# A decoder layer on 8 cores: transposes with a mask product in place of turning products, distances in PSUM, values directly behind their own unit

## Chip, cores and metric

The kernel runs on the 8 cores of one Trainium2 chip. Two cores share a batch element, each with two of its four blocks of 128 rows. There is no exchange between cores. The metric is the device time of the slowest core in microseconds. The engines of a core are TensorE (PE in the profile), VectorE (DVE), ScalarE (ACT), GpSimd (POOL) and SyncE (SP), each with its own queue worked off in order; they wait for each other on semaphores.

## The reference

The input x has 4 batch elements of 512 rows with 128 features, and there is a context of 77 rows for each. Three pre-norm blocks follow each other, each added to x:

```
x = x + attn(LN(x))          # 16 heads of 8 features
    s = relu(q k^T) * (1 + e^v) / (1 + e^(v - w |i-j|)),  causal: -inf above the diagonal
    softmax(s / sqrt(8)) v, then Wo + bo
x = x + cross(LN(x), ctx)    # one head of 128: softmax(q k^T / sqrt(128)) v, then Wo + bo
x = x + ffn(LN(x))
    flat = x (here already LN(x)); xn = LN(flat) * scale + bias
    a = xn attn_w^T + attn_b + flat
    h = gelu(a w1[e] + b1[e]);  eo = h w2[e] + b2[e]      # expert e by row block
    gelu(eo next_w^T + next_b)
```

Everything is in 32-bit floats.

## The kernel before

**Tiles.** A row block has 128 rows. A core owns two query blocks of one batch element: A is block 0 or 1, B block 3 or 2. With the causal mask A needs fewer keys than B, and in this split all cores do the same work. Five blocks are loaded, by the roles A, Y, Z, B and X. Their rows are normalized, turned by TensorE and projected to queries, keys and values.

**Gates.** The factor that depends on the distance |i-j| and on the head is a sigmoid, computed once for each of 16 heads over 4 blocks of distances: sixteen ScalarE instructions of 128 x 512 (line L425), written to `gate`. The distances stand in `dist`; GpSimd makes three blocks of them by iota and VectorE the fourth (L600). GpSimd then closes the diagonal block of each pair of gates by a select (L307).

**Steps and units.** The attention runs in 24 steps: 8 A steps with two heads of two blocks each (512 columns), 16 B steps with one head of three blocks (384 columns). Two A steps or four B steps are a unit of four heads; there are 8 units, u = 0 to 3 for A and 4 to 7 for B. For each unit TensorE computes the scores (`scores`, L902) into banks 0 to 3. For each step VectorE multiplies by the gate and takes the row maximum (L657 for A, L663 for B), then clips at 0 and subtracts the maximum (`shift`, L673 and L677) into one of 8 buffers `zbuf`. TensorE turns each 128 x 128 block of it (`turn_step`, L916) into bank 4 or 5, by a product of the block with the identity; a product in 32-bit floats shows as two instructions, a transpose as one. ScalarE takes the exponential from there (L524, L529) into `probT`. GpSimd sets the entries above the diagonal to 0 (`mask`, L381). TensorE multiplies by the values (`values`, L937), which also gives the sum of each row in a ninth column; the result, which stands turned, is copied by ScalarE (`o_copy`, L477), turned back by transposes (`turn_context`, L944) and saved (`ctx_save`).

**Order.** Each engine's order is written out by hand in a loop over the units. On TensorE, in round u: scores(u+1), values(u-1), the first half of the turns of unit u, turn_context(u-1), the second half. Between them stand side jobs: the products of the context (L856, L857), and the jobs "keys", "values" (L860 to L868) and two "weights" jobs (L885) that multiply w2 and next_w ahead of time for both experts. In rounds 4 to 6 stand A's stages behind the attention, as far as the first product of its expert (`up`, L1001), which comes before values(7). scores(u+1) waits until the gated scores of unit u have been read out of banks 0 to 3.

**Tail.** After values(7) come turn_context(7) and B's stages one by one: context, its turn, the output projection (L970, L972), statistics, xnorm and its turn (L975) and copy, the product with the keys of the context (L978), softmax, turn (L981), product (L984), statistics, normalization, turn (L987), xattn (L993, L995), up, Gelu and next (L1006, L1010), Gelu, sum, output. A's last product and Gelu stand between them. The bias b1 is brought into PSUM by a product of 4 rows (`bias_rows`, L953). `keep_warm` (L819) issues products of the identity with itself that nothing reads: 16 at the start, some before the first units, two in round 0, and 11 in the tail, a few ahead of each of several stages.

**Loads** stand on SyncE's queue (rows, side, row_sb, w2T, w1) and ScalarE's (head_in, wproj).

Of the kernel before, what the change touches and what calls it, by code (L numbers as in the profile page):

```python
# [16 lines left out]
ALU = mybir.AluOpType  # L17
# [3 lines left out]
BF16 = mybir.dt.bfloat16  # L21
# [4 lines left out]


# [20 lines left out]
COLS = ("bv", "bq", "ln_scale", "ln_bias", "attn_b", "b2A", "b2B")  # L48


def decoder_program(nc, rows, proj, head_cols, side_in, row_in, w1_in, w2T_in, out, CL, H):
# [36 lines left out]
    def halves_of(u):  # L88
# [4 lines left out]
    TURN_BANK, K_BANK, Q_BANK, V_BANK = (6, 7), 4, 5, (6, 7)  # L93
# [7 lines left out]
    JOBS = ("keys", "values", "weights0", "weights1")  # L101
# [3 lines left out]
    B_TAIL_BANK = {"context_turn": 2, "attn_out": 3, "xnorm_turn": 2, "xscore": 3, "xprob_turn": 2, "xout": 4,  # L105
                   "fnorm_turn": 2, "xattn": 5, "up": None, "next": 3}
    A_TAIL_BANK = {"up": None, "next": O_BANK}
    UP_BANKS = ((TAIL_BANK, TAIL_BANK), (1, 0))

    WARM = {"start": 16, "turn": 4, "masked": 2, "unit": 2}  # L110
    WARM_BEFORE = {"xscore": (O_BANK, 1), "xprob_turn": (O_BANK, 1), "xout": (O_BANK, 2), "fnorm_turn": (5, 3),
                   "xattn": (5, 2), "up": (4, 2)}

    with ExitStack() as ctx:
# [28 lines left out]
        dist = sb("dist", [P, GATE_COLS])  # L143
# [5 lines left out]
        max_za = sb("max_za", [P, H])  # L149
# [18 lines left out]
        b2_cols = side[:, len(MATS) * D + COLS.index("b2A"):len(MATS) * D + COLS.index("b2B") + 1]  # L168
        ctxT = side[:, len(MATS) * D + len(COLS):]
        row_sb = sb("row_sb", [FC, 2 * P + FC * P + 2 * P])  # L170
        b1_rows = [row_sb[:, t * P:(t + 1) * P] for t in range(2)]
        chunk_sel = row_sb[:, 2 * P:2 * P + FC * P]
        next_b, xattn_b = (row_sb[0:1, (2 + FC + k) * P:(3 + FC + k) * P] for k in range(2))
        w1 = sb("w1", [P, 2 * FF])
        w2T = sb("w2T", [P, 2 * FF])

        kpT = sb("kpT", [P, CL])
# [6 lines left out]
        out_b = sb("out_b", [2, D])  # L184
        w2n = sb("w2n", [P, 2, FC * D])
# [9 lines left out]
        xnorm = sb("xnorm", [P, 2, D])  # L195
        xnormT = sb("xnormT", [P, 2, P])
# [10 lines left out]
        hid = sb("hid", [P, 2, FF])  # L207
        act_out = sb("act_out", [P, 2, D])
# [7 lines left out]
        dist_near, dist_ready, v_opened, rows_masked, gate_open, gate_ready = (  # L216
# [28 lines left out]
        def up_half(t, k):  # L245
            half = slice(k * FF // 2, (k + 1) * FF // 2)
            return half, bank[:, UP_BANKS[t][k], half]

# [887 lines left out]
```

## Time and profile before

| | |
|---|---|
| median of 3 runs | 85.39 us (84.78 to 85.72) |
| profiled execution, its own time | 84.93 us |
| its span (first to last instruction, slowest core) | 83.2 us |
| spans of the 8 cores | 81.9 to 83.2 us |
| mean granted clock of TensorE by core | 0.917 to 0.938 |
| busy: TensorE / VectorE / ScalarE / GpSimd | 70.1 / 44.4 / 39.0 / 26.4 us |

The profile shows one execution on the slowest core, core 3. PE is TensorE's products, PEld its weight loads, which overlap them. Products are pipelined, so the length of a row holds a fixed latency once; the distance of starts within a row is its length less that, divided by the count. The granted clock is 1.00 for 2.4 GHz and 0.50 for 1.2 GHz.

### The profile page before, as it was taken

To read this page: it belongs to the slowest core of one execution; us is meant where nothing else is said; L and a number is where in the kernel's file an instruction comes from. 1 tells how busy PE (TensorE), PEld (TensorE's weight loads), DVE (VectorE), ACT (ScalarE), POOL (GpSimd) and SP (SyncE) were. 2 spreads that over 40 slices of the span, in tenths; PEclk is the share of its full clock that TensorE was granted. 3 is DMA by queue.
4 is the path that set the end of the run, shared out by engine and by line. 5 is a ranking of instruction groups with operands and counts; after the bars stand their busy time and mean duration, and the time that the engine had idled before them with its cause. 6 is when DMAs were issued, how large, how long until landed. Compare 5 with 4: busy or idle time off the path is not lost.

```text
span 83.2 us, 1768 instructions; the slowest of 8 cores (81.9 to 83.2 us)
## 1 busy us (share of the span) xinstructions
PE 70.1 (84%) x629; PEld 57.8 (69%) x629; DVE 44.4 (53%) x195; ACT 39.0 (47%) x94; POOL 26.4 (32%) x73
## 2 busy tenths in 40 slices
PE   2996998939999999995799399969993499999970
PEld 2995776838886968594489159947992276899850
DVE  0095779966749559543795779930132631351200
ACT  1499999994653417068126502542551009201130
POOL 6039347618211061357431343250130110050000
PEclk9999999999999999999999985899999955556999
DMA  1979900000000000000000000000000000000001
GB/s 22 249 144 279 315 37 0 12 0 0 0 0 8 0 0 0 0 4 12 0 0 0 0 0 0 4 8 0 0 0 0 0 8 0 0 0 0 20 11 32
DMA packets 1457, 2.42 MB, mean 29 GB/s; under 512 B 292, under 2 KB 1060, under 8 KB 1448
## 3 DMA queue, kind: packets, MB, share of 16 engines
q1 hardware_dynamic: 1160, 2.09, 9.9%
q10 hardware_dynamic: 288, 0.22, 0.8%
q8 instruction: 5, 0.08, 0.4%
q14 instruction: 4, 0.03, 0.1%
HBM read 2.18 MB, written 0.13 MB: 28 GB/s over the span
## 4 chain that ended last, share of the span: by engine, by line
PE 62%; ACT 21%; DMA 4%; DVE 4%; issue 3%; POOL 3%; POOLq 0%; DVEq 0%
PE bank L916 18%; ACT gate L425 14%; PE bank L937 7%; PE bank L819 6%; PE bank L902 6%; DMA head_in<-in_heads 4%; PE bank L1010 4%; PE bank L953 4%; PE bank L885 2%; PE bank L1001 2%; ACT L470 2%; PE bank L1006 1%; PE bank L944 1%; ACT probT L524 1%; ACT probT L529 1%
## 5 line engine op out<-in xcount | busy, mean ns | idle before, releaser
L916 PE MATMUL bank<-ident,zbuf 128*128 128x128 f32 x160 | 22.5, 291 | 0.0
L916 PEld LDWEIGHTS bank<-ident,zbuf 128*128 128x128 f32 x160 | 20.3, 202 | 1.9 <-issue 1.2
L819 PE MATMUL bank<-ident 128*128 128x128 f32 x70 | 13.0, 341 | 2.9 <-POOL ident L275 1.6
L819 PEld LDWEIGHTS bank<-ident 128*128 128x128 f32 x70 | 12.0, 253 | 3.8 <-POOL ident L275 1.6
L381 POOL TENSOR_SCALAR_AFFINE_SELECT probT<-probT 128x256 f32<-128x256 f32 x16 | 6.8, 426 | 24.2 <-ACT probT L529 12.7
L425 ACT ACTIVATE gate<-dist,minus_v,head_in 128x512 f32<-128x512 f32 x16 | 11.4, 802 | 0.2 <-DVE dist L600 0.2
L529 ACT ACTIVATE probT<-bank 128x384 f32<-128x384 f32 x16 | 7.9, 494 | 6.6 <-PE bank L916 6.5
L663 DVE CUSTOM_DVE_ANT_0 zbuf<-bank,gate,max_zb 128x384 f32<-128x384 f32 x16 | 9.0, 613 | 2.8 <-PE bank L902 2.8
L657 DVE CUSTOM_DVE_ANT_0 zbuf<-bank,gate 128x128 f32<-128x128 f32 x32 | 7.1, 286 | 3.7 <-PE bank L902 3.7
L477 ACT COPY o_sb<-bank 128x256 f32<-128x256 f32 (+1 forms) x8 | 2.6, 320 | 12.0 <-PE bank L937 12.0
L902 PE MATMUL bank<-kT,q_masked 32*128 32x128 f32 (+1 forms) x96 | 6.6, 374 | 0.4 <-DVE max_az L657 0.2
L937 PE MATMUL bank<-probT,v_all 128*9 128x128 f32 x160 | 6.3, 287 | 0.0
L524 ACT ACTIVATE probT<-bank 128x512 f32<-128x512 f32 x8 | 4.7, 593 | 3.2 <-PE bank L916 3.2
L677 DVE TENSOR_SCALAR zbuf<-zbuf,max_b 128x384 f32<-128x384 f32 x16 | 6.1, 444 | 0.0
L937 PEld LDWEIGHTS bank<-probT,v_all 128*9 128x9 f32 x160 | 3.7, 92 | 2.7 <-issue 2.2
L673 DVE SCALAR_TENSOR_TENSOR zbuf<-zbuf,max_az 128x512 f32<-128x512 f32 x8 | 5.6, 736 | 0.0
L355 POOL TENSOR_TENSOR t_rstd<-t_rstd,mhalf 128x1 f32<-128x1 f32 x4 | 2.4, 693 | 7.8 <-DVE t_rstd L698 7.8
L307 POOL TENSOR_SCALAR_AFFINE_SELECT gate<-gate 128x256 f32<-128x256 f32 x8 | 3.7, 464 | 3.5 <-ACT gate L425 3.5
L902 PEld LDWEIGHTS bank<-kT,q_masked 32*128 32x128 f32 x96 | 3.5, 184 | 1.6 <-POOL q_masked L300 0.6
L504 ACT ACTIVATE xprob<-xlogit,xmax 128x77 f32<-128x77 f32 x2 | 0.7, 358 | 5.8 <-DVE xmax L749 5.8
L713 DVE TENSOR_TENSOR ctx_m<-ctx_b,ctx_add 128x108 f32<-128x108 f32 x1 | 0.5, 486 | 5.2 <-ACT ctx_b L488 5.2
L1010 PE MATMUL bank<-w2n,hid 128*128 128x128 f32 x16 | 3.2, 364 | 0.0
(154 smaller groups left out, 101.4 us busy)
## 6 DMA issues: line engine op xcount, KB each, us to landing
w2T<-in_w2T SPq DMA_DIRECT2D x1, 512.0 KB, 6.8
w<-in_w SPq DMA_DIRECT2D x1, 512.0 KB, 7.9
side<-in_side SPq DMA_DIRECT2D x1, 384.0 KB, 6.4
res<-in_rows SPq DMA_DIRECT2D x1, 192.0 KB, 3.1
wproj<-in_proj ACTq DMA_DIRECT2D x1, 192.0 KB, 3.5
side<-in_side SPq DMA_DIRECT2D x1, 170.0 KB, 5.4
res<-in_rows SPq DMA_DIRECT2D x1, 128.0 KB, 3.1
out_x<-y_out SPq DMA_DIRECT2D x2, 64.0 KB, 1.6
```

What stands on the lines that cost most here:

```text
L381: pool.affine_select(out=diag, in_=diag, compare_op=ALU.is_ge, fill=0.0, base=0, pattern=[[0, 2], [1, P]], channel_multiplier=-1).then_inc ...
L425: nc.scalar.activation(gate[:, h, :], dist[:, :], ACT.Sigmoid, bias=minus_v[:, h:h + 1], scale=w_in[:, h:h + 1]).then_inc(gate_open, 1)
L529: nc.scalar.activation(probT[:, u % 2, hl, :, :].rearrange("p k n -> p (k n)"), bank[:, 4 + s % 2, 0:BW], ACT.Exp).then_inc(exped, 1)
L657: last = dve.tensor_tensor_reduce(z[:, at], bank[:, h % HG, role * P:(role + 1) * P], gate[:, h, role * P:(role + 1) * P], 1.0, 0.0, ALU.m ...
L663: last = dve.tensor_tensor_reduce(z[:, 0:BW], bank[:, h % HG, 0:BW], gate[:, h, P:4 * P], 1.0, max_zb[:, h:h + 1], ALU.mult, ALU.max, max_ ...
L673: dve.scalar_tensor_tensor(out=blocks, in0=blocks, scalar=0.0, in1=tops.to_broadcast([P, 4, P]), op0=ALU.max, op1=ALU.subtract).then_inc(s ...
L677: dve.tensor_scalar(z[:, 0:BW], z[:, 0:BW], 0.0, max_b[:, h:h + 1], ALU.max, ALU.subtract).then_inc(shifted, 1)
L819: mm(bank[:, b, 0:P], ident[:, :], ident[:, :], start=True, stop=True)
L902: last = mm(bank[:, i, at:at + n], q_masked[quarter(i), u % G, Q_COLS[q]:Q_COLS[q] + P], kT[quarter(i), K_COLS[key]:K_COLS[key] + n], star ...
L916: last = mm(bank[:, 4 + s % 2, k * P:(k + 1) * P], zbuf[:, s % ZS, k * P:(k + 1) * P], ident[:, :], start=True, stop=True)
L937: last = mm(bank[32 * i:32 * i + VW, O_BANK, at:at + P], v_all[:, role, (u % G) * HG + i, :], probT[:, u % 2, i, k, :], start=alone or n = ...
L1010: last = mm(b[:, 0:D], hid[:, t, c * P:(c + 1) * P], w2n[:, t, c * D:(c + 1) * D], start=False, stop=(c == FC - 1))
```

## The change

- `turn_step` uses a transpose for each block. On the diagonal blocks it adds, in the same bank, a product of a 16-bit identity (`ident_low`) with `closed`, which holds -1e30 where the key lies behind the query, so the exponential gives 0 there. GpSimd's `mask` goes.
- The distances are brought into bank 5 by products with the identity (`distances`), behind the 16 unread products of the start; the gates read them there. GpSimd makes `minus_v`.
- values(u) stands at the end of round u, behind the unit's own exponentials. `o_copy(u)` follows in the same round. The last unit's values are computed unturned, head by head, straight into the layout that VectorE reads, so that o_copy(7) and turn_context(7) go.
- The normalization in front of the cross attention is moved into its weights (`centre_wq`): the output projection is also computed turned (`attn_turned`), and xnorm, its turn and its copy go.
- b1 becomes the per-partition bias of Gelu, which now runs once for each of four chunks; `bias_rows` go. For A the product of w2 and next_w ahead of time goes; A computes `down` and then next.
- A's fnorm turn, xattn, up, down and next stand in B's tail, in between B's stages. The unread products of the tail and of round 0 go.
- `flat` is made by GpSimd. Some copies go from VectorE to ScalarE. GpSimd's masked queries are made one by one between the gates.

```diff
-    TURN_BANK, K_BANK, Q_BANK, V_BANK = (6, 7), 4, 5, (6, 7)
+    TURN_BANK, K_BANK, Q_BANK, V_BANK, DIST_BANK = (6, 7), 3, 4, (6, 7), 5
...
-    WARM = {"start": 16, "turn": 4, "masked": 2, "unit": 2}
-    WARM_BEFORE = {"xscore": (O_BANK, 1), "xprob_turn": (O_BANK, 1), "xout": (O_BANK, 2), "fnorm_turn": (5, 3),
-                   "xattn": (5, 2), "up": (4, 2)}
+    WARM = {"start": 16, "turn": 4, "masked": 2, "xscore": 0, "xout": 0}
...
+            pool.wait_ge(ld_head, 16)
+            pool.tensor_scalar(minus_v[:, :], v_in, -1.0, 1.0, ALU.mult, ALU.mult).then_inc(v_negated, 1)
...
+            def closed_keys():
+                link(pool.memset(closed[:, :], 0.0))
+                link(pool.affine_select(out=closed[:, :], in_=closed[:, :], compare_op=ALU.is_ge, fill=CLOSED, base=0,
+                                        pattern=[[1, P]], channel_multiplier=-1))
+                pool.wait_ge(ident_ready, 1)
+                pool.tensor_scalar(ident_low[:, :], ident[:, :], 1.0, 1.0, ALU.mult, ALU.mult).then_inc(low_ready, 1)
...
             close_gates(1)
+            closed_keys()
             close_gates(2)
             close_gates(3)
             close_gates(4)
-            mask_heads(0)
-            for s in range(5, A_STEPS):
-                close_gates(s)
+            mask_heads(0, 1)
+            close_gates(5)
+            mask_heads(0, 2)
+            close_gates(6)
+            mask_heads(0, 3)
+            close_gates(7)
...
-            act.wait_ge(dist_ready, 3)
+            act.wait_ge(v_negated, 1)
+            act.wait_ge(dist_ready, 1)
             for h in range(H):
-                nc.scalar.activation(gate[:, h, :], dist[:, :], ACT.Sigmoid, bias=minus_v[:, h:h + 1],
+                nc.scalar.activation(gate[:, h, :], bank[:, DIST_BANK, :], ACT.Sigmoid, bias=minus_v[:, h:h + 1],
                                      scale=w_in[:, h:h + 1]).then_inc(gate_open, 1)
...
+            def distances():
+                b = bank[:, DIST_BANK, :]
+                pe.wait_ge(dist_made, 2)
+                pe.wait_ge(consts_ready, 1)
+                mm(b[:, 0:3 * P], ident[:, :], dist[:, :], start=True, stop=True)
+                mm(b[:, 3 * P:4 * P], ident[:, :], dist[:, P:2 * P], start=True, stop=False)
+                pe.wait_ge(ld_head, 16)
+                mm(b[:, 3 * P:4 * P], ones_row[:, :], far_off[0:1, :].to_broadcast([1, P]), start=False, stop=True
+                   ).then_inc(dist_ready, 1)
...
                 if s == 0:
-                    pe.wait_ge(k_copied, 1)
+                    pe.wait_ge(q_copied, 1)
+                    pe.wait_ge(low_ready, 1)
                 elif s == 1:
-                    pe.wait_ge(q_copied, 1)
+                    pe.wait_ge(gate_open, H)
                 else:
                     pe.wait_ge(exped, s - 1)
+                diagonal = (1, 3) if s < A_STEPS else (0,)
                 for k in range(4 if s < A_STEPS else 3):
-                    last = mm(bank[:, 4 + s % 2, k * P:(k + 1) * P], zbuf[:, s % ZS, k * P:(k + 1) * P], ident[:, :],
-                              start=True, stop=True)
+                    at = bank[:, 4 + s % 2, k * P:(k + 1) * P]
+                    last = turn(at, zbuf[:, s % ZS, k * P:(k + 1) * P], ident[:, :])
+                    if k in diagonal:
+                        last = mm(at, ident_low[:, :], closed[:, :], start=False, stop=True, skip_group_check=True)
                 last.then_inc(turned, 1)
...
+                if u == UNITS - 1:
+                    for i in range(HG):
+                        pe.wait_ge(exped, last_step(u) - HG + 2 + i)
+                        at = bank[:, O_BANK, 2 * P + 32 * i:2 * P + 32 * i + VW]
+                        for n, (role, k, _) in enumerate(products):
+                            last = mm(at, probT[:, u % 2, i, k, :], v_all[:, role, (u % G) * HG + i, :],
+                                      start=n == 0, stop=n == len(products) - 1)
...
+                elif name == "attn_turned":
+                    mm(b[:, 0:P], mat["wo"], cnormT[:, t, :], start=True, stop=False)
+                    last = mm(b[:, 0:P], res_bo[:, t, :], ident[:, :], start=False, stop=True)
...
             keep_warm(START_BANK, WARM["start"])
+            distances()
             turn_rows(0)
...
             for u in range(UNITS):
                 if u + 1 < UNITS:
                     scores(u + 1)
-                if u >= 1:
-                    values(u - 1)
...
                 for s in halves_of(u)[0]:
                     turn_step(s)
                 if u >= 1:
                     turn_context(u - 1)
-                if u == 2:
+                if u == G:
+                    job(2)
+                elif u == G + 1:
+                    stage("attn_out", 0)
+                    stage("attn_turned", 0)
+                elif u == G + 2:
+                    stage("xprob_turn", 0)
+                for s in halves_of(u)[1]:
+                    turn_step(s)
+                if u == 0:
+                    project(2)
+                elif u == 1:
+                    context_products()
+                elif u == 2:
+                    job(0)
+                elif u == 3:
                     job(1)
                 elif u == G + 1:
                     stage("xscore", 0)
...
+                elif u == G + 2:
+                    stage("xout", 0)
+                values(u)
+                if u == G:
+                    stage("context_turn", 0)
+            stage("fnorm_turn", 0)
+            stage("context_turn", 1)
+            stage("xattn", 0)
+            stage("attn_out", 1)
+            stage("attn_turned", 1)
+            up(0)
+            stage("xscore", 1)
+            keep_warm(O_BANK, WARM["xscore"])
+            stage("xprob_turn", 1)
+            stage("xout", 1)
+            keep_warm(O_BANK, WARM["xout"])
+            stage("fnorm_turn", 1)
+            down((0, 1))
+            stage("xattn", 1)
+            down((2, 3))
+            up(1)
+            stage("next", 0)
+            stage("next", 1)
```

## Rows read from the trace of the kernel before

**Rows 1.** The page: span, busy time of TensorE, granted clock in 40 slices.
```profile
span 83.2 us, 1768 instructions; the slowest of 8 cores (81.9 to 83.2 us)
...
PE 70.1 (84%) x629; PEld 57.8 (69%) x629; DVE 44.4 (53%) x195; ACT 39.0 (47%) x94; POOL 26.4 (32%) x73
...
PEclk9999999999999999999999985899999955556999
```

**Rows 2.** Chain that ended last: start us, length us, engine, tile, line, count.
```profile
4.49 11.43 ACT gate L425 x16
...
21.42 0.22 PE bank L944 x2
...
44.51 1.40 PE bank L916 x12
...
48.94 1.19 PE bank L937 x24
50.12 2.71 PE bank L916 x12
...
61.86 0.82 PE bank L937 x24
...
62.70 0.28 ACT o_sb L477
...
66.46 0.48 PE bank L975
...
80.93 0.29 DVE y_out L782
```

**Rows 3.** Windows: stretch, length; busy PE, PEld, DVE, ACT, POOL; clock; DMA.
```profile
18.60:40.90 22.30, 20.66 (x232) 16.62 (x231) 13.74 (x63) 10.80 (x33) 9.08 (x26) 1.00 0.01 2
40.90:62.70 21.80, 19.55 (x211) 15.73 (x210) 12.62 (x46) 8.59 (x28) 6.84 (x19) 0.92 0.00 1
62.70:81.20 18.50, 15.43 (x71) 12.62 (x71) 6.07 (x25) 4.06 (x11) 1.62 (x3) 0.72 0.02 4
```

**Rows 4.** Timeline of the start and of unit 1: start us, length us.
```profile
1.58 5.35 PE L819 MATMUL bank<-ident 128*128 128x128 f32 x32 [1.58 <-POOL ident L275]
...
17.34 0.57 ACT L524 ACTIVATE probT<-bank 128x512 f32<-128x512 f32 x1
...
18.61 0.73 PE L902 MATMUL bank<-kT,q_masked 32*128 32x128 f32 x16
```

**Rows 5.** The page's groups: VectorE in A steps (L657, L673) and B steps.
```profile
L663 DVE CUSTOM_DVE_ANT_0 zbuf<-bank,gate,max_zb 128x384 f32<-128x384 f32 x16 | 9.0, 613 | 2.8 <-PE bank L902 2.8
L657 DVE CUSTOM_DVE_ANT_0 zbuf<-bank,gate 128x128 f32<-128x128 f32 x32 | 7.1, 286 | 3.7 <-PE bank L902 3.7
...
L677 DVE TENSOR_SCALAR zbuf<-zbuf,max_b 128x384 f32<-128x384 f32 x16 | 6.1, 444 | 0.0
...
L673 DVE SCALAR_TENSOR_TENSOR zbuf<-zbuf,max_az 128x512 f32<-128x512 f32 x8 | 5.6, 736 | 0.0
```

**Rows 6.** Windows around the two falls of the granted clock.
```profile
46.00:48.00 2.00, 0.74 (x3) 0.44 (x3) 1.42 (x7) 1.11 (x5) 0.89 (x4) 1.00 0.00 0
50.00:52.00 2.00, 2.00 (x13) 1.95 (x10) 2.00 (x7) 0.52 (x2) 0.73 (x2) 0.50 0.00 0
...
64.00:66.00 2.00, 1.07 (x5) 0.72 (x5) 0.87 (x5) 0.00 (x0) 0.00 (x0) 1.00 0.00 0
66.00:68.00 2.00, 1.54 (x6) 1.15 (x6) 0.90 (x4) 0.00 (x0) 0.55 (x1) 0.55 0.00 0
```

**Rows 7.** Timeline of ScalarE: a copy from PSUM and what follows it.
```profile
37.52 0.61 ACT L466 COPY w2n<-bank 128x512 f32<-128x512 f32 x1
38.00 1.11 ACT L529 ACTIVATE probT<-bank 128x384 f32<-128x384 f32 x2
```

**Rows 8.** Groups of B's tail: unread products and bias rows.
```profile
L819 PE MATMUL bank<-ident 128*128 128x128 f32 x22 | 5.3, 380 | 0.0
...
L953 PE MATMUL bank<-row_sb 4*128 4x256 f32 x4 | 2.1, 670 | 0.0
```

More of the change, by code:

```diff
@@ L47, with decoder_program @@
 LATE_MATS = 6
-COLS = ("bv", "bq", "ln_scale", "ln_bias", "attn_b", "b2A", "b2B")
-def decoder_program(nc, rows, proj, head_cols, side_in, row_in, w1_in, w2T_in, out, CL, H):
+COLS = ("bv", "bq", "ln_scale", "ln_bias", "attn_b", "b2A", "b2B") + tuple(f"b1{t}{c}" for t in "AB" for c in range(4))
+def decoder_program(nc, rows, proj, head_cols, side_in, row_in, w1_in, w2_in, out, CL, H):
     D = P
@@ L98, in decoder_program @@
     Q_COLS = {"A": 0, "Z": P, "B": 2 * P}
-    JOBS = ("keys", "values", "weights0", "weights1")
+    JOBS = ("keys", "values", "weights")
     SIDE_COLS = {"xkey": slice(0, CL), "xkey_b": slice(CL, 2 * CL), "out_b": slice(2 * CL, 2 * CL + D),
                  "xval": slice(2 * CL + D, 2 * CL + 2 * D), "attn_c": slice(2 * CL + 2 * D, 2 * CL + 2 * D + 1)}
[L105 to L108, printed above, removed]
-    WARM = {"start": 16, "turn": 4, "masked": 2, "unit": 2}
-    WARM_BEFORE = {"xscore": (O_BANK, 1), "xprob_turn": (O_BANK, 1), "xout": (O_BANK, 2), "fnorm_turn": (5, 3),
-                   "xattn": (5, 2), "up": (4, 2)}
+    B_TAIL_BANK = {"context_turn": 0, "attn_out": 1, "attn_turned": 2, "xscore": 3, "xprob_turn": 0, "xout": 2,
+                   "fnorm_turn": 3, "xattn": 0, "next": 0}
+    A_ATTN_COLS = {"attn_out": 0, "attn_turned": P}
+    UP_AT = ([(5, c * P) for c in range(4)], [(1 + c, 0) for c in range(4)])
+    WARM = {"start": 16, "turn": 4, "masked": 2, "xscore": 0, "xout": 0}
     with ExitStack() as ctx:
@@ L465, in job @@
                 else:
-                    last = nc.scalar.copy(w2n[:, k - 2, :], b)
+                    last = nc.scalar.copy(w2n[:, :], b)
                 last.then_inc(job_done, 1)
@@ L506, in stage @@
                 elif name == "hidden":
-                    for k in range(2):
-                        half, b = up_half(t, k)
-                        act.wait_ge(done["up"][t], 2 if t == 0 else k + 1)
-                        nc.scalar.activation(hid[:, t, half], b, ACT.Gelu).then_inc(done[name][t], 1)
+                    for c in range(FC):
+                        act.wait_ge(done["up"][t], c + 1 if t else 1)
+                        nc.scalar.activation(hid[:, t, c * P:(c + 1) * P], up_part(t, c), ACT.Gelu, bias=b1_col[t][c]
+                                             ).then_inc(done[name][t], 1)
+                elif name == "down_copy":
+                    act.wait_ge(done["down"][t], 1)
+                    nc.scalar.activation(eoT[:, :], tail_bank("down", t)[:, 0:P], ACT.Identity, bias=col["b2A"]
+                                         ).then_inc(done[name][t], 1)
                 elif name == "act":
@@ L1041, in _ @@
                     stage("xscore", 0)
[L1042 to L1068 removed]
+                elif u == G + 2:
+                    stage("xout", 0)
[20 more added lines that the diff above has]
+            stage("next", 1)
 def kernel(**inputs):
```

401 lines of the change are left out of this document (172 added, 229 removed).

## The prediction

> **What bounds the kernel now.** The page first: TensorE (PE) is busy for 84% of the span, no other engine for more than 53%, and the granted clock is full but for one slice near 50 us and five in the tail [rows 1]. The chain of waits then gives three stretches [rows 2]. First the sixteen gates on ScalarE, 11.43 us from 4.49, back to back; the first exponential follows at 17.34 and the third scores at 18.61 to 19.34 [rows 4]. Next the units, up to 62.68, where the last values end. Last B's tail, up to 81.22; 2.0 us of output follow. The windows view says what limits the units: PE is busy 40.2 of 44.1 us, VectorE (DVE) 26.4, ScalarE (ACT) 19.4 [rows 3]. In the tail PE is busy 15.4 of 18.5 us, at 0.72 of its clock. So the units are bound by PE, and by its turns above all: L916 turns a 128x128 block by two products with the identity, twelve instructions in 1.40 us (0.117 each), 160 of them in all, while L944, a transpose, is one instruction per block, two in 0.22 (0.11 each) [rows 2].
>
> **The parts, one by one.** Times are on the profiled execution: span 83.2 us, time 84.93, so 1.73 lie around it. The median of the runs is 85.39, 0.46 above; I add that at the end.
>
> *Gates from PSUM.* The distances become PE products and stand in PE's queue behind the sixteen unread start products, which end at 6.93 [rows 4]. They are five block columns' worth of two instructions at 0.11, with the latency about 1.1: ready at 8.0, where the gates start at 4.49 now. That is 3.5 us on the first stretch. DVE's two small instructions on that path go. A gate takes 11.43 / 16 = 0.714 of ACT. Reading PSUM may shorten it: the copy of 512 elements from PSUM starts at 37.52 and the next instruction at 38.00, 0.48 later [rows 7], but it has no per-partition scale and bias. So a gate lies between 0.48 and 0.714; I take 0.67, near the upper end, since scale and bias stay: 0.7 us back, 3.7 at most. The exponentials start 2.8 us later, near 20.2. The table load between stays.
>
> *Values behind their own unit.* values(u) now stands ahead of scores(u+2) in PE's queue and waits for the unit's last exponential, and for unit 0 also for two ACT copies. What is queued behind it is scores(2), for which DVE waits. First exponentials to 21.2, copies to 22.0, values and scores 1.2: scores(2) end at 23.2, against 19.34, so 3.9 us behind, the 2.8 included. In later units the same wait is covered: DVE works 3.1 us on the next A unit, while turn (0.6), exponential (0.6), values (0.6) and scores (0.7) take 2.5. The cover is 0.6 us thick; with PE at half rate it is gone and PE sets the pace.
>
> *Turns and mask.* 80 blocks at 0.11 are 8.8 us, where 160 instructions at 0.117 stood (18.7). The mask adds 32 products of 16-bit type. No row has one: from nothing to the 0.117 of a 32-bit instruction, 0 to 3.7 us; I take half, 0.06 each, 1.9 us, because one of the two instructions of a 32-bit product must fall away. It cuts PE by 8.0 us over the whole kernel (18.7 - 8.8 - 1.9). POOL's sixteen masks of probabilities go, and with them the last wait of values; POOL has slack, so this alone is worth nothing. POOL's new work (minus_v, the closed keys, flat of both tiles) delays mask_heads(0, 1) and so scores(1) by some 1.5 us, hidden because the exponentials start only at 20.2.
>
> *Other PE work in the units.* Out of this stretch go one weights job, A's bias rows, xnorm turn, fnorm turn, xattn and up: 36 instructions at 0.117, 4.2 us. The values of unit 0 (0.6) move ahead of it. attn_turned comes (0.5), and the last unit's values, 24 instructions with 128 columns of weights, take 2.6 in place of 0.82. 72 of the blocks and 28 of the mask products lie here, which makes the saving on turns 7.2. The 1.8 us that today's low clock costs here (below) are a matter of the clock term. PE then has 40.2 - 7.2 - 4.2 - 0.6 - 1.8 + 0.5 + 1.8 = 28.7. DVE, from its lines: an A unit is 8 x 7.1/32 + 2 x 5.6/8 = 3.2, a B unit 4 x 9.0/16 + 4 x 6.1/16 = 3.8 [rows 5]. Two A units and four B units still to come are 21.6, with A's stages 24; from the last shift to the last values it is 2 more. The two engines are near each other, so I take PE's 28.7 and 1.3 of waits: **30 us at full clock**, against 43.3 now (62.68 - 19.34).
>
> *The clock.* It decides how much of that is kept. It fell to 0.50, the 1.2 GHz level, after a stretch in which PE waited (46 to 48: 0.74 of 2 us busy), and again after 64 to 66 (1.07 of 2) [rows 6]. At that level twelve turns took 2.71 us in place of 1.40, and 24 values 1.19 in place of 0.82 [rows 2]. The new order makes PE wait nearly the whole time from 16 to 22 us, so I expect the low level when the units begin. All at the low level, PE gives: three A iterations of 5.3 (turns 8 x 0.22 + 4 x 0.12, context turn 0.44, values 0.8, scores 1.0 between 0.66 and 1.3, a job 0.6, a wait 0.3), three of B of 7.3, the last 8.6: **47 us**. Between 30 and 47 I take a third at the low level: 30 + 17/3 = 35.7. PE is then busy without a gap, as it was from 50 to 52 us (2.00 of 2), and behind that stretch the twelve turns took 1.40 us again.
>
> *B's tail, 18.5 us now.* Out: 11 unread products (22 instructions, 5.3) and the bias rows of B (2.1) [rows 8]; the copy and turn behind the last values (0.28 and some 0.3) and the centring turn (0.48) with its copy [rows 2], about 1.3; A's next, 2.7. That is 11.4. Where an unread product ran behind another engine's step, only its excess counts: 7.0 to 9.4 come off. In: attn_turned, A's up, down and next, 24 instructions at 0.117 to 0.226, 2.8 to 5.4, partly behind B's waits: 1.4 to 5.4. So the tail lies between 10.5 and 16.9. I take 18.5 - 7.5 + 4 = **15**, near the upper end, because the low clock is likely here. Splitting Gelu in four with bias columns costs ACT a little, hidden behind up. The loads keep their queue and order on SP; row_sb shrinks.
>
> Sum: 23.2 + 35.7 + 15 + 2.0 (output) + 1.73 + 0.46 = 78.1, **78 us**.
>
> **Rivals.** *1. The clock never matters* (4.2 is output, what lies around the span, and the 0.46): 23.2 + 30 + 13 + 4.2 = 70.4. For it: PE would be busy nearly all the 30 us. Against: the six idle microseconds before.
>
> *2. Two thirds low, falling and coming back by turns*: 23.2 + 41.3 + 16 + 4.2 = 84.7, no change. For it: on this core the clock fell once in the units already, with PE busier than it will be.
>
> *3. Slower: the low clock stays through the units.* The place is L916. The products that turn scores today are ordinary ones, and it was a run of them with which the clock came back. After the change more than a third of PE's time in a unit is transposes (2.2 of 5.3 us at the low level). If they don't carry the clock, PE at half rate is the bound, and values ahead of scores makes DVE and ACT wait for it. 23.2 + 47 + 16.9 + 4.2 = 91.3. It turns the change into a loss once more than three quarters of the unit phase run low (23.2 + 30 + 17 x 0.77 + 16 + 4.2 = 86.5). For it: the turns are the largest group of PE. Against: no row has a stretch made of transposes, and scores, values and jobs are ordinary products.
> The Trainium skill (TensorE: Matmul & The Clock Gate, Part 4: PE-mode transpose) says that the full clock doesn't engage for transpose mode, which isn't counted as busy in the same way. By that rule the time is this rival's, 91.3, where the forecast has 78. The trace before shows transposes only by ones to threes, so it neither agrees nor speaks against it.
>
> *4. A transpose in this stream costs as much as two products* (ident and data alternate with the mask's weights). PE then saves only the moved work: 23.2 + 42 + 15 + 4.2 = 84.4. Against it: L944's 0.11, though these transposes follow each other only in twos.
>
> **How the numbers follow.** Forecast (73 to 82): 0.50. Rival 1: 0.13. Rival 2: 0.12, half of it faster, a third the same, the rest slower. Rival 3: 0.20. Rival 4: 0.05. Within 1% is what a measurement can't tell from no change. Faster: 0.13 + 0.50 + 0.06 + 0.01 = 0.70; same: 0.04 + 0.02 = 0.06; slower: 0.02 + 0.20 + 0.02 = 0.24. The range 69 to 89 leaves out less than half of rival 1 and somewhat more than half of rival 3. It is wide because the clock has two levels.
>
> **What would show it.** The first gate near 8.0 us and 0.67 each; the first exponential near 20; eight transposes of an A unit near 1 us at full clock; the mean granted clock of the units, near 0.85 for the forecast, 0.55 for rival 3; DVE without gaps in the units for rival 1; last values near 59, the tail 15. I am wrong if the gates start near 4.5, if mask products cost more than 0.12, or if the clock stays at one level throughout.

## The result, and the profile after

The changed kernel takes 81.28 us (median of 4 runs, 80.76 to 81.54) against 85.56 for the kernel before (4 runs, 84.78 to 85.90): ratio 0.953, 95% interval 0.941 to 0.966. It is faster; the forecast of 78.0 was 3.3 us too low, and of its terms one was too high and two too low. In some executions the cores of one die run longer at a lower clock: medians are over all executions, ratios and their intervals over the others alone. The profiled execution took 81.12 us, 0.16 below the median. Its page: busy time by engine, TensorE in 40 slices of 2 us, and the granted clock, against [rows 1].

```profile
span 79.4 us, 1614 instructions; the slowest of 8 cores (76.3 to 79.4 us)
...
PE 61.8 (78%) x552; PEld 50.4 (63%) x552; DVE 41.7 (53%) x186; ACT 39.8 (50%) x103; POOL 22.5 (28%) x63
...
PE   2999907977867977999859978799799560899960
...
PEclk9999995599999999999999999999755555555555
```

PE lost 8.3 us of work, but the span fell by 3.8. The clock row shows where to look: low in slices 7 and 8 (12 to 16 us), full from slice 9 to 28, low from 29 to the end, where the tail in [rows 1] has five low slices and comes back. The chain of waits, against [rows 2]; first the start and unit 0, then the last values and A's part of the tail:

```profile
1.58 5.61 PE bank L823 x32
7.19 0.65 PE bank L830 x2
...
8.06 0.43 PE bank L833 x2
8.57 10.81 ACT gate L429 x16
...
20.89 0.95 ACT probT L542 x2
...
23.13 0.66 PE bank L919 x16
23.79 0.37 PE bank L936 x2
24.16 0.06 PE bank L938
24.21 0.23 PE bank L936 x2
...
54.07 2.59 PE bank L958 x24
...
60.56 1.71 PE bank L980 x8
...
77.10 0.29 DVE y_out L789
```

The gates (L429) start at 8.57 where they started at 4.49, each 0.676 long (10.81 / 16). The first exponential comes at 20.89, the third scores end at 23.79. The last values, L958, end at 56.66; the last step of the tail, L789, at 77.4. The same three stretches as windows (length; busy PE, PEld, DVE, ACT, POOL with counts; granted clock; DMA), against [rows 3]:

```profile
9.85:12.34 2.49, 0.00 (x1) 0.00 (x1) 0.72 (x3) 2.49 (x5) 1.94 (x6) 0.96 0.28 114
23.80:56.70 32.90, 28.59 (x344) 22.15 (x344) 24.66 (x105) 18.06 (x60) 8.31 (x27) 1.00 0.01 2
56.70:77.40 20.70, 15.69 (x62) 13.43 (x61) 5.29 (x22) 6.22 (x18) 3.04 (x5) 0.50 0.01 3
```

| stretch | before | forecast | measured |
|---|---|---|---|
| to the end of the third scores | 19.3 | 23.2 | 23.8 |
| to the end of the last values | 43.3 | 35.7 | 32.9 |
| B's tail | 18.5 | 15 | 20.7 |
| output, and what lies around the span | 3.7 | 3.7 | 3.7 |
| sum (the forecast also holds 0.46 to the median) | 84.9 | 78.1 | 81.1 |

So two questions go to the chip: why the units take 32.9 us at the full level (2.4 GHz) where 30 were worked out, and why the tail grew by 2.2 us although 11 unread products and the bias rows left it. What PE waited for in the units (total, times, longest), and the tail by pieces:

```profile
PE bank L965 <- ACT probT L547: 1.6, 3, 0.7
PE bank L878 <- ACT wq_mid L460: 1.1, 1, 1.1
PE bank L919 <- DVE max_b L678: 0.6, 2, 0.4
PE bank L874 <- ACT v_all L443: 0.6, 1, 0.6
```
```profile
54.00:56.00 2.00, 2.00 (x21) 2.00 (x19) 0.55 (x3) 0.69 (x3) 1.13 (x4) 1.00 0.03 8
56.00:58.00 2.00, 1.41 (x9) 1.15 (x9) 0.85 (x4) 0.27 (x1) 1.21 (x2) 0.63 0.00 0
...
62.00:70.00 8.00, 4.22 (x17) 3.37 (x16) 2.66 (x11) 2.94 (x8) 1.86 (x3) 0.50 0.00 0
70.00:77.40 7.40, 6.75 (x26) 5.56 (x25) 0.94 (x3) 2.39 (x7) 0.00 (x0) 0.50 0.03 9
```

In the first, two of the four waits are for side work on ACT (the centred query weights, the copy of v). In the second, the clock falls directly behind the last values and doesn't come back, although PE is busy 6.75 of the 7.4 us from 70 on.

That is the longest core. The clock fell on all eight cores, between 56 and 59 us, but on the other seven it came back once or twice. Core 4 runs the same program and is level with core 6 up to 62 us (last values to 56.7, granted clock 0.62 against 0.63 in 56:58, then 0.50). Then core 4 has:

```profile
62.00:70.00 8.00, 4.23 (x19) 3.58 (x19) 3.01 (x12) 2.94 (x8) 1.86 (x3) 0.71 0.00 0
70.00:77.40 7.40, 3.58 (x25) 2.90 (x23) 0.59 (x2) 1.96 (x7) 0.00 (x0) 0.96 0.06 18
```

Its last step ends at 74.2 us, that of core 6 at 77.4. In this one execution, what is left of the tail at 62 us costs 3.2 us more where the clock stays low.

### The profile page after: what moved, and what is told of

It reads as the page before. It is cut to its first block, busy times and chain, and to the rows that moved or that the text cites. A ratio compares the mean times of both kernels' runs of the same rounds, so it can differ in the third digit from the quotient of the medians.

```text
span 79.4 us, 1614 instructions; the slowest of 8 cores (76.3 to 79.4 us)
## 1 busy us (share of the span) xinstructions
PE 61.8 (78%) x552; PEld 50.4 (63%) x552; DVE 41.7 (53%) x186; ACT 39.8 (50%) x103; POOL 22.5 (28%) x63
## 4 chain that ended last, share of the span: by engine, by line
PE 55%; ACT 26%; DVE 7%; issue 5%; POOL 4%; DVEq 0%; POOLq 0%; ACTq 0%
ACT gate L429 14%; PE bank L936 8%; PE bank L823 7%; PE bank L919 5%; PE bank L980 4%; PE bank L965 4%; ACT probT L547 3%; PE bank L958 3%; ACT probT L542 3%; PE bank L1036 3%; PE bank L989 2%; ACT L483 2%; DVE zbuf L678 2%; PE bank L1025 1%; PE bank L938 1%
## 5 line engine op out<-in xcount | busy, mean ns | idle before, releaser
L936 PE MATMUL bank<-ident,zbuf 128*128 128x128 f32 x80 | 13.3, 281 | 0.4 <-DVE zbuf L692 0.2
L429 ACT ACTIVATE gate<-bank,minus_v,head_in 128x512 f32<-128x512 f32 x16 | 10.8, 814 | 4.2 <-PE bank L833 4.2
L936 PEld LDWEIGHTS bank<-ident,zbuf 128*128 128x128 f32 x80 | 8.7, 141 | 4.1 <-DVE zbuf L692 2.4
L823 PE MATMUL bank<-ident 128*128 128x128 f32 x44 | 7.7, 346 | 1.6 <-POOL ident L285 1.6
L823 PEld LDWEIGHTS bank<-ident 128*128 128x128 f32 x44 | 7.5, 260 | 1.8 <-POOL ident L285 1.6
L919 PE MATMUL bank<-kT,q_masked 32*128 32x128 f32 (+1 forms) x96 | 6.6, 374 | 1.8 <-DVE max_az L672 1.1
L965 PE MATMUL bank<-probT,v_all 128*9 128x128 f32 x136 | 5.0, 273 | 2.7 <-ACT probT L547 1.6
L938 PE MATMUL bank<-closed,ident_low 128*128 128x128 bf16 x32 | 7.0, 219 | 0.0
L919 PEld LDWEIGHTS bank<-kT,q_masked 32*128 32x128 f32 x96 | 3.5, 184 | 3.4 <-issue 1.9
L394 POOL TENSOR_SCALAR weight_b<-weight_b,head_in 128x4 f32<-128x4 f32 x4 | 1.1, 271 | 12.1 <-ACT weight_b L557 12.1
L311 POOL TENSOR_SCALAR q_masked<-q_plain,row_mask 128x128 f32<-128x128 f32 (+1 forms) x7 | 3.8, 549 | 2.2 <-ACT q_plain L438 2.1
L628 DVE TENSOR_SCALAR norm<-res,mv,rstd 128x128 f32<-128x128 f32 x5 | 1.5, 385 | 4.8 <-POOL rstd L305 4.8
L789 DVE TENSOR_TENSOR y_out<-act_out,res 128x128 f32<-128x128 f32 x2 | 0.6, 292 | 6.4 <-ACT act_out L531 6.4
```

Source lines behind the costliest of these rows:

```text
L429: nc.scalar.activation(gate[:, h, :], bank[:, DIST_BANK, :], ACT.Sigmoid, bias=minus_v[:, h:h + 1], scale=w_in[:, h:h + 1]).then_inc(gate_ ...
L823: mm(bank[:, b, 0:P], ident[:, :], ident[:, :], start=True, stop=True)
L919: last = mm(bank[:, i, at:at + n], q_masked[quarter(i), u % G, Q_COLS[q]:Q_COLS[q] + P], kT[quarter(i), K_COLS[key]:K_COLS[key] + n], star ...
L936: last = turn(at, zbuf[:, s % ZS, k * P:(k + 1) * P], ident[:, :])
L938: last = mm(at, ident_low[:, :], closed[:, :], start=False, stop=True, skip_group_check=True)
L965: last = mm(bank[32 * i:32 * i + VW, O_BANK, at:at + P], v_all[:, role, (u % G) * HG + i, :], probT[:, u % 2, i, k, :], start=alone or n == 0,
```

## The experiments

Each kernel is the changed one with the edit shown. Times are medians. The ratio is to the kernel before on the same chip (85.2 to 85.5 us in each set), with its 95% interval. Windows and waits are of the longest core where no other is named.

### 1. Turns as products again

```diff
-                    last = turn(at, zbuf[:, s % ZS, k * P:(k + 1) * P], ident[:, :])
+                    last = mm(at, zbuf[:, s % ZS, k * P:(k + 1) * P], ident[:, :], start=True, ...)
```


> The changed kernel with the turns of the scores as products with the identity again (two instructions a block), the mask product kept. Theory: the transposes are what took the load off TensorE; 80 blocks at 0.12 more are 9.4 us of TensorE, of which the part beyond the present waits of TensorE in the units (about 5 of 33 us) comes through: 4 to 6 us slower than the changed kernel, some 86 us, with the last values near 61. Rival (the Trainium skill's rule that transposes don't hold the clock): with ordinary products the clock would be held longer into the tail, and the granted clock there rises above 0.6; the time then stays within 2 us of the changed kernel. Second rival: the units are bound by the waits between the engines, not by TensorE, and the time moves by less than 1 us.

**90.17 us**, ratio 1.058 (1.051 to 1.064): 8.9 us above the changed kernel, slower than before. The page of this kernel:

```profile
PE 72.7 (82%) x632; PEld 62.1 (70%) x632; DVE 41.6 (47%) x186; ACT 40.9 (46%) x103; POOL 22.4 (25%) x63
```

PE has 10.9 us more work (80 blocks by two instructions of 0.117 in place of one of 0.11 would be 9.9) and 8.9 us come through, more than the 4 to 6 expected, which had part of it hidden; the last values end at 66.0 on its longest core, 9.3 later (61 expected). The units are bound by PE's queue, and the turns are worth more than the 4.3 us that the whole change gained. The rival fell too: on the longest core the clock falls behind the last values as in the changed kernel, and its mean in the tail is 0.58 (on three other cores it held until 70 us or later).

### 2. The gates' distances in SBUF

```diff
-            distances()
+            dve.tensor_scalar(dist[:, 3 * P:4 * P], dist[:, P:2 * P], far_off, None, ALU.add)
...
-                nc.scalar.activation(gate[:, h, :], bank[:, DIST_BANK, :], ACT.Sigmoid, ...
+                nc.scalar.activation(gate[:, h, :], dist[:, :], ACT.Sigmoid, ...
```


> The changed kernel with the distances in SBUF as before: no distance products, VectorE makes the fourth block, the gates read SBUF. Theory: the place behind the 16 unread products costs 4.1 us and reading PSUM gives back 0.6 (16 x 0.038), so the first exponential comes 3.4 us sooner (17.4 instead of 20.8) and the time falls by about 3.4 us, to 78. Rival: scores(1) and VectorE's first two units end near 22.5 anyway, so that the start is not set by the gates alone; then less than 1.5 us are gained.

**78.23 us**, ratio 0.917 (0.911 to 0.924): 3.0 us faster than the changed kernel. The chain:

```profile
4.06 11.40 ACT gate L429 x16
15.48 1.28 ACT L483
16.98 0.95 ACT probT L542 x2
```

A gate is 0.713 again, 0.6 us more for sixteen, but they start 4.5 earlier and the exponentials 3.9; 3.0 of these reach the end, near the 3.4 expected. The distances cost more than reading them from PSUM returns. (The diff leaves out one line: without bank 5 in use, the second step waits for the queries' copy again and not for the last gate.) With the gates early, PE is busy for only 0.48 of the 2 us from 16 to 18, and behind that its clock is 0.86, 0.50 and 0.79 in the three windows from 18 to 24.

### 3. Scores ahead of values again

```diff
                 if u + 1 < UNITS:
                     scores(u + 1)
+                if u >= 1:
+                    values(u - 1)
...
-                values(u)
```


> The changed kernel with values(u-1) behind scores(u+1) again, everything else kept. Theory: values ahead of scores holds back VectorE, which waited 1.30, 0.95, 1.01 us and more for scores in the units; six such waits of 0.6 to 1.3 go, the unit phase shortens by 3 to 5 us, to 77 to 79 us in all. Rival: the loop is closed by the exponentials and copies of ScalarE as well, the wait goes elsewhere and the time stays within 1 us. Second rival: values one unit later delay A's context and with it A's stages, which end nearer to B's tail: slower by 1 us.

**82.84 us**, ratio 0.971 (0.965 to 0.977): 1.5 us slower than the changed kernel. The theory fell. What PE waited for here:

```profile
PE bank L919 <- DVE max_b L678: 3.7, 2, 2.2
PE bank L878 <- ACT wq_mid L460: 1.1, 1, 1.1
PE bank L874 <- ACT v_all L443: 0.6, 1, 0.6
```

The waits for side work are the same with either order, since the jobs stand ahead of both. And where the scores of B's units wait for DVE, the values now wait behind them: L919's 0.6 became 3.7, while the waits of the values for exponentials fell from 1.6 to 0.4. The new order fills that wait. The time is nearest the second rival (1 us slower, as A's context comes later), and DVE's wait for POOL at A's context did grow, from 1.9 to 2.5 us; no run tells the two apart.

### 4. Transposes in place of the unread products of the start

```diff
-            keep_warm(START_BANK, WARM["start"])
+            for _ in range(2 * WARM["start"]):
+                turn(bank[:, START_BANK, 0:P], ident[:, :], ident[:, :])
```


> The changed kernel with the 16 unread products of the start (32 instructions) replaced by 32 transposes of the identity. It tells whether transposes raise the clock. If they count like products, the distance of two starts falls from 0.21 to 0.11 us near 5 us, as it does with products, and the last ends near 7.2. If they don't (the rule of the Trainium skill), it stays 0.21 to the end: 32 x 0.213 = 6.8, ending near 8.5, and the products behind them (distances, projections) are slow too: the gates start 1.5 to 2 us later and the time rises by as much.

**81.17 us** (one run), no different from the changed kernel's profiled 81.12. Timeline (start, length):

```profile
1.58 5.63 PE L1041 MATMUL bank<-ident 128*128 128x128 f32 x32 [1.58 <-POOL ident L285]
```

Thirty-two transposes take 5.63 us, the thirty-two instructions of sixteen products 5.61. Both start at the low level (0.21 from one to the next) and run at 0.11 before they end, so a run of nothing but transposes raises the clock, and as early. It is so on all eight cores: the last of the start's instructions ends between 6.7 and 8.1 us here, between 6.9 and 8.4 in the changed kernel.

### 5. Unread products in the tail

```diff
             stage("fnorm_turn", 0)
+            keep_warm(4, 4)
...
-            keep_warm(O_BANK, WARM["xscore"])
+            keep_warm(4, 4)
...
-            keep_warm(O_BANK, WARM["xout"])
+            keep_warm(4, 8)
```


> Unread products stand again in B's tail: four behind A's final norm turn, four behind B's cross scores, eight behind B's projection, where PE waits for another engine. In the changed kernel PE's granted clock is 0.50 from 57 us to the end on the longest core, and the tail takes 20.7 us. Theory (the tail is long because PE waits in it, and the removed products would have kept the clock): the clock stays or comes back above 0.8 in the tail, up and down cost 0.21 per instruction in place of 0.42, and the time falls by 3 to 6 us, to 75 to 78. Rival (the clock falls behind the last values whatever stands in the tail): the clock is 0.50 in most of the tail all the same, and the time is the same or up to 2 us longer, 81 to 83.

**77.76 us**, ratio 0.910 (0.905 to 0.915): 3.5 us faster with 32 more instructions. The whole tail, and its pieces:

```profile
57.30:73.50 16.20, 14.10 (x94) 12.53 (x93) 5.25 (x22) 5.90 (x18) 3.08 (x5) 0.89 0.02 5
...
58.00:60.00 2.00, 2.00 (x11) 2.00 (x10) 0.31 (x2) 0.18 (x1) 0.00 (x0) 0.50 0.00 0
60.00:62.00 2.00, 2.00 (x14) 2.00 (x14) 0.83 (x4) 0.45 (x2) 0.54 (x1) 0.70 0.00 0
62.00:64.00 2.00, 1.72 (x14) 1.37 (x12) 0.69 (x3) 0.79 (x3) 0.02 (x1) 1.00 0.00 0
```

The clock still falls behind the last values, on all eight cores, but on all of them it is back before 62 and stays. The tail takes 16.2 in place of 20.7. This is where the expected gain went: the products whose removal I had booked as 7 to 9.4 us saved had held the clock.

### 6. A's last stages left out

Leaves out A's up, down and next (A's output is another sum).

```diff
-            up(0)
...
-            down((0, 1))
...
-            down((2, 3))
...
-            stage("next", 0)
```


> Leaves out A's up, down and next layer with their Gelu and copies; A's output is another sum, and the rest stands. Prices what the change moved into B's tail. Theory (A's 24 instructions lie on the path of the tail, since they cost 0.42 each at the low clock and B's waits are short): on the longest core up takes 1.7, down 1.7, next some 0.8 us; they are on the path but for B's waits of 2 to 3 us, so the time falls by 2 to 4 us, to 77 to 79. Rival (they lie beside B's waits for ACT and POOL and cost nothing): under 1 us.

**79.10 us**, ratio 0.925 (0.921 to 0.930): 2.2 us, the theory's lower end. At the low level A's stages take 1.71 (up), 1.70 (down) and 1.44 (next), 4.9 together, so rather more than half hides in B's waits. (An instruction takes 0.21 there; the 0.42 of the expectation is a product's two.) The clock is low in most of the tail here too.

### 7. Centring the query weights a round earlier

```diff
                 elif u == 1:
                     context_copies()
-                elif u == 2:
                     centre_wq()
```


> ACT centres the A query weights one round of units earlier, so that it no longer stands ahead of the exponential that job 0 and the next scores wait for. In the changed kernel PE waited 1.1 us for that step (line 878). Theory (the units are 2.9 us longer than forecast because side jobs' copies on ACT stand in the way of PE and DVE): 1 us faster, 80 to 80.7. Rival (PE's queue is the bound and the wait only moves to the next unit): within 0.4 us of the changed kernel, 81 to 81.6.

**80.21 us** (78.70, 80.16, 80.26 and 80.27; no interval, but all are below the changed kernel's lowest, 80.76): 1.1 us by the medians, as expected, 2.1 by the lowest of each, so the size is less certain than in the other runs. The wait of L878 is gone from the list, and none has grown in the units by as much.

### 8. The last values in the old form

```diff
-                if u == UNITS - 1:
-                    for i in range(HG): ...       # 24 products, probT the weights, 9 columns of v move
...
+            turn_context(UNITS - 1)               # behind 24 products with v the weights, and a copy
```


> The last unit's values are made as in the kernel before: the probabilities' turns as weights against the values' 9 columns the other way round, a copy and a turn behind them, in place of 24 products with 128 columns of weights each and 9 that move (2.6 us, directly ahead of the clock's fall). Theory (the 2.6 us of values with almost nothing moving are what the clock falls behind): the stretch is shorter by 1.8 us, 0.9 of it spent on copy and turn, and the clock stays above 0.8 for some us more; 1 to 4 us faster, 77 to 80. Rival (the form doesn't matter to the clock, the tail's waits do): 0.50 from about 57 us again and within 1 us of the changed kernel, 80.5 to 82.

**79.22 us**, ratio 0.926 (0.920 to 0.932): 2.0 us faster. Windows of its longest core:

```profile
56.00:58.00 2.00, 1.16 (x26) 0.64 (x18) 0.35 (x1) 0.42 (x2) 1.81 (x5) 1.00 0.00 0
58.00:60.00 2.00, 1.19 (x6) 1.23 (x7) 0.86 (x4) 0.11 (x1) 0.47 (x1) 0.69 0.00 0
60.00:62.00 2.00, 2.00 (x11) 2.00 (x11) 0.84 (x4) 0.50 (x2) 0.19 (x1) 0.50 0.00 0
```

The time is what the theory gave (77 to 80). Its account holds on a part of the cores: on this one and two others the clock falls between 58 and 59 us, now behind stretches in which PE waits; on the other five it stays at 1.00 until 62.7 us or later. In the changed kernel it had fallen on all eight by some 59 us. The form plays a part, and it isn't the whole.

### 9 to 11. Together

Kernel 9 has the edits of 2, 5 and 7, and DVE takes the context of A's last unit three steps later (`if u == G + 1 and k == 3`). Kernel 10 is kernel 9 with 8's values, the first four unread products standing between copy and turn. Kernel 11 is kernel 9 with `keep_warm` of 0, 4 and 4.

> The steps that paid, together: distances in SBUF (3.0 us), centring a round earlier (1.1), unread products in B's tail (3.5), and the context of A's last unit on DVE behind the exponentials' shifts of the next, so that DVE doesn't wait for POOL (up to 1.2 us if nothing else is late). Theory (the costs lie in separate stretches, start, units, tail, and add up): 81.3 - 3.0 - 1.1 - 3.5 = 73.7, and down to 72.5 with the last step. Rival (the stretches are coupled by the clock, which was low in the first units once the gates came early, and the tail's clock depends on when the fall comes): 75 to 77.

> As e9_all, with the last unit's values in the form of the kernel before, a copy and a turn behind them, and four of the unread products in the wait between. Theory A (the 2.6 us of products with 9 moving columns is what the clock falls behind): the clock stays at 1.00 past the last values and the time is 1 to 2 us below e9_all. Theory B (the fall comes at this point whatever the form): within 0.5 us of e9_all, since the shorter values (0.84 for 2.6) are paid back by copy, turn and the unread products.

> As e9_all without the four unread products behind A's final norm turn (they took 1.28 us there, with PE already busy) and with four in place of eight behind B's projection. Theory (the unread products keep the clock only where PE waits, and half of them are excess): 1 us below e9_all, clock 1.00 from 62 us on as with them. Rival (they are what brings the clock back behind the fall at 58): the low level stays for most of the tail and the time is 2 us or more above e9_all.

**73.56 us**, ratio 0.866 (0.860 to 0.872), against 73.7 from the sum of the single runs, as if the costs lay in separate stretches. The sum is no proof of it, as kernel 9 has the later context besides, which was expected to give up to 1.2 more, and kernel 2's low clock from 18 to 22 us stands here too. What the later context is worth can't be read from that sum; DVE's wait for POOL there fell from 1.9 to 0.3 us. Kernel 10: **72.97 us**, ratio 0.851 (0.844 to 0.859), 0.6 below kernel 9 by the medians and 1.3 by the ratios, between its two theories in time. Kernel 11: **75.45 us**, ratio 0.876 (0.865 to 0.887), whose interval meets kernel 9's; by the ratios 0.9 us longer, so the expected saving of 1 us is not there, and a cost isn't shown. On its longest core the clock fell a second time at 64 us and stayed low. First kernel 9, its longest core and then its core 0, then kernel 10, behind the last values:

```profile
50.00:52.00 2.00, 2.00 (x21) 1.99 (x20) 0.91 (x6) 0.98 (x3) 0.62 (x3) 1.00 0.03 8
52.00:54.00 2.00, 2.00 (x16) 2.00 (x16) 0.91 (x4) 0.27 (x1) 1.72 (x3) 0.78 0.00 0
54.00:56.00 2.00, 2.00 (x12) 2.00 (x11) 0.29 (x1) 0.00 (x0) 0.00 (x0) 0.50 0.00 0
```
```profile
50.00:52.00 2.00, 2.00 (x20) 2.00 (x20) 0.34 (x1) 0.00 (x0) 1.73 (x5) 1.00 0.03 8
52.00:54.00 2.00, 2.00 (x17) 1.87 (x17) 0.86 (x4) 0.59 (x2) 0.62 (x1) 1.00 0.00 0
```
```profile
52.00:54.00 2.00, 1.24 (x23) 0.95 (x14) 0.35 (x1) 0.54 (x2) 1.89 (x4) 1.00 0.00 0
54.00:56.00 2.00, 1.11 (x10) 0.91 (x8) 0.84 (x4) 0.00 (x0) 0.15 (x1) 1.00 0.00 0
56.00:58.00 2.00, 2.00 (x18) 1.87 (x17) 0.85 (x5) 0.64 (x2) 0.33 (x1) 1.00 0.00 0
```

On its longest core kernel 9's PE is recorded busy throughout, yet its clock falls. Kernel 10's PE is busy for little more than half of the first 4 us, and its clock stays at 1.00 to the end of the tail. What differs is what stood there: 2.58 us of products with 9 moving columns in kernel 9, the old values, four unread products and a turn in kernel 10. The other cores keep this from being a rule. In kernel 9 the clock fell behind the last values on four of the eight cores (1, 2, 3 and 5); on the other four, core 0 among them, it stayed at 1.00 behind the same 9-column products (49.2 to 52.0 us on core 0). By cores, the fall behind the last values stands so:

| form of the last values | unread products directly behind them | cores on which the clock fell |
|---|---|---|
| 9 columns moving (changed kernel, kernels 3, 4, 6, 7) | no | 8 of 8 in each |
| 9 columns moving (kernels 1 and 2) | no | 5 of 8, 7 of 8 |
| 9 columns moving (kernel 11, unread products only further back) | no | 8 of 8 |
| 9 columns moving (kernels 5 and 9) | yes | 8 of 8, 4 of 8 |
| old (kernel 8) | no | 3 of 8 |
| old (kernels 10 and 12) | yes | 0 of 8, 0 of 8 |

So the fall was rarer with the old form and stayed away on all cores only with the old form and the unread products together. Neither the 9-column products nor the unfilled waits bring it every time, and what decides on a core is open.

### 12. Unread products in the wait of unit 0

```diff
+                if u == 0:
+                    pe.wait_ge(gated, last_step(1) + 1)
+                    keep_warm(0, 8)
                 values(u)
```


> As e10_all_old_values, with eight unread products (16 instructions, some 1.8 us at full clock) ahead of the values of unit 0, where PE waited 2.4 us for ACT (16.98 to 19.33) and behind which its clock fell to 0.50 until 23. Theory (it is PE's wait that the clock falls behind, here as in the tail): the clock stays at 1.00 from 18 to 24, the values, scores and turns of that stretch cost half, and the time falls by 0.7 to 1.5 us, to 71.5 to 72.3. Rival (the stretch is paced by ACT's exponentials and DVE, so PE's clock there costs nothing): within 0.4 us of e10_all_old_values (73.0). Second rival (the unread products end late and hold up the values): 0.3 to 1 us longer.

**71.67 us**, ratio 0.839 (0.834 to 0.844): the fastest, 1.3 us below kernel 10 (0.7 to 1.5 expected), 13.5 below the kernel before and 9.6 below the changed one. In kernel 10 the granted clock of the windows 18:20 and 20:22 was 0.81 and 0.50; here:

```profile
16.00:18.00 2.00, 2.00 (x17) 1.61 (x15) 2.00 (x16) 1.97 (x4) 0.76 (x2) 1.00 0.01 4
18.00:20.00 2.00, 1.93 (x29) 1.59 (x27) 0.51 (x1) 1.23 (x4) 0.60 (x2) 1.00 0.00 0
20.00:22.00 2.00, 2.00 (x34) 1.81 (x30) 1.17 (x11) 0.86 (x2) 2.00 (x6) 1.00 0.00 0
```

## Why the prediction was right or wrong

**Start: right, within 0.7 us.** Start products to 7.2, distances to 8.5 (8.0 forecast), 0.676 for a gate (0.67), exponentials at 20.9 (20.2), third scores to 23.8 (23.2). Of the 0.6, the start products gave 0.3 (7.19 for 6.93) and the distances 0.2 (1.3 for 1.1). A gate that reads PSUM is 0.038 us shorter than the 0.714 of before. The Trainium skill (Perfetto Trace Analysis, Optimizing Scalar/DVE Operations) puts ScalarE's access at some 93 ns on SBUF and 51 on PSUM, 42 apart: this trace agrees.

Not seen: the distances stand behind unread products whose length depends on when the clock rises (5.61 us here, 6.21 and 6.69 on the longest cores of kernels 5 and 6), and the gates inherit that.

A second thing not seen: POOL's statistics for the second half stand behind its first gates, so PE is idle from 9.85 to 12.34. It is hidden, because the exponentials start at 20.9.

**Turns and mask: right in size.** In the turn at 23.79 four transposes take 0.60 with the latency of the first, the second pair 0.23, and a mask product 0.06, as taken. Kernel 1 puts their worth at 8.9 us. Rival 4 falls.

**PE's work in the units: right** at 28.7 against 28.59 busy. **The waits: mis-sized,** 1.3 against 4.3. The prediction looked at DVE as the second bound; the waits came from side work on ACT (0.6 and 1.1) and the exponentials (1.6): three times the values waited for these, up to 0.7 us, where the prediction saw a cover of 0.6. Kernel 7 shows the 1.1 as time; kernel 3 shows that the order of values and scores isn't the cause.

**The clock in the units: wrong.** The step "I take a third at the low level" added 5.7 us and measured none. It rests on "the new order makes PE wait nearly the whole time from 16 to 22 us", and that is what failed: scores, turns and projections fill the stretch, and PE is busy for 4.3 of the 6 us:

```profile
16.00:18.00 2.00, 1.27 (x22) 0.95 (x14) 1.53 (x15) 2.00 (x5) 1.26 (x3) 1.00 0.00 0
18.00:20.00 2.00, 1.61 (x25) 1.37 (x26) 2.00 (x9) 1.98 (x4) 1.88 (x3) 1.00 0.00 0
20.00:22.00 2.00, 1.43 (x12) 1.01 (x9) 2.00 (x16) 1.99 (x5) 0.29 (x1) 1.00 0.04 12
```

The clock fell earlier, behind the idle 9.85 to 12.34 that the prediction didn't have, was back before 16 us and stayed at 1.00 to 56 us. That a long wait at this place brings the low level was not wrong in itself: kernels 2 and 10 have the wait and, on three and six of their eight cores, the low level behind it; kernel 12 fills the wait and has it on none. So the term was 35.7 against 32.9, two errors that cancel in part. (The bound of 47 adds up to 46.4 from its own parts, 0.2 in the term.) For the units rival 1 (the clock never matters) was right, and rivals 2 and 3 fell. For rival 3 stood the Trainium skill's rule (TensorE: Matmul & The Clock Gate, Part 4: PE-mode transpose) that the full clock doesn't engage for transposes; the units' 1.00 and kernel 4 contradict it for transposes of 32-bit data.

**The tail: wrong, outside its own bounds** (10.5 to 16.9 against 20.7). The step that failed is "only its excess counts: 7.0 to 9.4 come off". It priced the unread products by their length and kept the clock that they had held, 0.72. At 0.50 the rest costs more: B's `up` takes 1.73 us where it took 1.13, the eight instructions of its last product 2.02 where they took 1.10, and cores 4 and 6 of one execution differ by 3.2 us through the clock alone. Kernel 5 gives 4.5 us of the tail back (16.2, inside the bounds, but with 16 unread products in it where the forecast had none); kernel 8 shows a second cause, the new form of the last values, 2.6 us long as forecast, without which the clock held longer on five of eight cores. A's stages, taken at 4 between 1.4 and 5.4, are worth 2.2 (kernel 6). The sum also has no term for A's xattn, which the change moved into the tail as well (0.9 us there).

The total lies in the range by luck: 2.8 us too much in the units, where the clock was taken too low, stood against 5.7 too little in the tail, where it was taken too high, and 0.6 too little at the start. With the units right, the forecast would have been near 75.

## What to carry to other kernels

Unread products are priced by what the clock does without them: before removing them, cost the stretch behind at the low level, and after a change look at the granted clock of each stretch, not at its mean. A turn of 32-bit data is one transpose in place of two products; where PE's queue is the bound, nearly all of that comes through. Look at side jobs that stand in an engine's queue ahead of a step for which the bound engine waits: moving one by a round gave some 1 us for nothing.

## What the runs showed of the hardware

- Transposes of 32-bit blocks raised the clock as ordinary products did, on all eight cores of either kernel: on the longest cores 32 took 5.63 us against 5.61.
- The recorded busy time doesn't tell whether the clock holds. It fell behind 2.6 us of products with 9 moving columns at 2.00 of 2 us busy (changed kernel and kernel 5 on all cores, kernel 9 on four of eight), and held where PE was recorded busy 1.24, 1.11 and then 2.00 of 2 (kernel 10, whose clock held there on all eight cores). At the low level, 6.75 of 7.4 us busy did not bring it back in the changed kernel on its longest core; on core 4 it had come back in 62 to 70, at 4.23 of 8 us busy. Why is open: no run varied the moving columns by themselves.
- Cores that run the same program differ in their clock: in the profiled execution of the changed kernel their means were 0.835 to 0.910 and their spans 79.4 to 76.3 us. In kernel 12, where all means were 0.989 to 1.000, the spans were 69.2 to 70.1. The clock fell at different times on different cores (56 to 59 us in the changed kernel) and came back on some only. Where it held, the spread of the cores was narrower, and the slowest sets the time.
